# Attention and ternary feed-forward layer on eight cores: inputs in long rows, and the values of the second batch made inside the first attention units

## The chip, the cores and the metric

The kernel runs on the 8 cores of one Trainium2 chip. Each core takes 2 of the 16 batch rows and all weights; no core speaks to another. The metric is the device time of the slowest core in microseconds (us), the median over several executions. Each core has TensorE (PE, matrix products; its weight loads are listed as PEld), VectorE (DVE), ScalarE (ACT), GpSimd (POOL), SyncE (SP, which here issues nearly all transfers), and 16 DMA engines. The engines run their own instruction streams and wait for each other on semaphores.

## The reference

Cross-attention, then a feed-forward with ternary weights, each with a residual:

```python
x = x + xattn(layernorm(x), ctx, ctx, mask, Wq, bq, Wk, bk, Wv, bv, Wo, bo)   # 16 heads of 32
x = x + ffn(layernorm(x), w_gate, w_up, w_down)

def weight_quant(w):                    # ternary: -1, 0, 1 times the mean magnitude
    scale = 1.0 / clip(mean(abs(w)), 1e-05)
    return clip(round(w * scale), -1.0, 1.0) / scale
def act_quant(x):
    scale = 127.0 / clip(max(abs(x), axis=-1), 1e-05)
    return clip(round(x * scale), -128.0, 127.0) / scale
def bitlinear(x, w): return einsum('bsi,oi->bso', act_quant(x), weight_quant(w))
def ffn(x): return bitlinear(silu(bitlinear(x, w_gate)) * bitlinear(x, w_up), w_down)
```

x is (16, 224, 512), ctx (16, 750, 512), gate and up (2048, 512), down (512, 2048), all float32. Keys whose mask is 0 are left out. The mask is 1 only in the padded tail, so the kernel first counts the ones ahead of the last window of 192 keys and, where there are none, works on that window alone (the fast phase, which is the one that runs).

## The kernel before

A core has 448 tokens in four tiles of 112 rows, and 2 x 192 keys in four half windows of 96. The order on each engine is written out by hand in `fast_phase`; nothing is scheduled by a program.

Start. `first_loads` issues the mask's row and the first two blocks of 128 input rows of the key weights and the context (`load_keys`), each a transfer of its own. All engines then branch on the flag. `next_loads` issues x in two transfers, blocks 2 and 3 of the keys, wq, biases, mask, bv and wv; after it come gate in four parts, bo, up in four parts, wo, and down, whose part k waits until gate's part k is ternary (it takes its raw buffer). TensorE multiplies the key blocks as they come (`pe_keys`), turns the normalised x (`turn`), and makes queries (`pe_queries`, 4).

Scores stage. For 8 pairs (batch, four heads), in the order of SCORES, TensorE writes scores to banks 0 to 3 and VectorE takes their largest values (`largest`), which free the banks for the next pair. Between the scores stand the values of the four half windows j (`pe_values`, pV[j] in bank 4 + j, two of four k per slot, then all of j = 3), which VectorE adds bv to (`values`). j = 0 and 1 are batch 0, j = 2 and 3 batch 1. VectorE also makes the mean magnitude of gate (`tern.mean`) and two of gate's four parts ternary here. Then the maxima are split in three bf16 parts (`parts`), turned by TensorE (`turn_maxima`) and copied (`place_maxima`).

Units. For 8 units n (batch n // 4, heads 4g to 4g + 3) TensorE makes turned scores, ScalarE exponentials (two), TensorE weighs the values (`weigh`) and VectorE normalises (`normalise`: a reciprocal and a product). TensorE is one unit ahead with its scores. In between, VectorE does gate's last two parts and the mean of up ahead of normalisation 0, and a part of up after each of normalisations 0 to 3; ScalarE sums the magnitudes of down; TensorE projects tile 0 after weighing 4 and tile 1 after weighing 5. Each projection waits for the normalised output of its batch (`o_taken` 4 or 8).

The totals of magnitudes (`total_of(m)`) are four columns of bank 6, which is pV[2] as well. In the scores stage TensorE therefore waits once, at i = 6, for `mean_chain` 1, the first reading of gate's totals, ahead of values 2; up's total comes later. Turning waits for all four `v_taken`, and so does the first weighing.

The feed-forward (`pe_main`, `act_main`, `dve_main`) follows and is not touched, but for where its small buffers lie: the normalised and rounded x are in the context's buffer, the turned output of attention (`oT`) in wv's.

## Time and profile before

| | us |
|---|---|
| median of 3 runs (172.88 to 174.47) | 173.06 |
| the profiled execution, whole | 171.42 |
| its span on the slowest core (7), first to last instruction | 166.8 |
| spans of the eight cores | 165.1 to 166.8 |

Busy over the span, core 7: TensorE 140.9 us (84%), VectorE 108.4 (65%), ScalarE 80.5 (48%), GpSimd 10.0 (6%). The DMA engines are busy in the first 60 us and again near 70, and move 20.05 MB. All times below are us from the span's start on core 7. "Idle before" is time in which the engine did nothing ahead of an instruction, with what ended it; the granted clock (PEclk) is a share of 2.4 GHz, and 0.50 is 1.2 GHz. A float32 product of two operands shows as two records (passes) of matmul.

### The profile page before, as it was taken

The page shows a single profiled execution, that of the slowest core. Times are in us where ns is not written, and L with a number is a line of the kernel's source. Part 1 is how long each engine was busy: PE and PEld are TensorE (multiplying, and loading weights), DVE is VectorE, ACT ScalarE, POOL GpSimd, SP SyncE. Part 2 cuts the span into 40 slices and gives each one's busy share as a digit, 9 for nine tenths or more (in the row PEclk, how much of TensorE's full clock was granted, in tenths as well). Part 3 has the DMA queues.
Part 4 walks back from the last instruction along what each step waited for, and adds up shares of the span by engine and source line. Part 5 has one row for each costly group of instructions (what it writes and reads, how often), then busy time and mean ns, then how long its engine had stood idle before and what let it go on. Part 6 is the DMA issues. An engine that isn't in the chain of part 4 may idle for free.

```text
span 166.8 us, 2685 instructions; the slowest of 8 cores (165.1 to 166.8 us)
## 1 busy us (share of the span) xinstructions
PE 140.9 (84%) x1054; PEld 78.8 (47%) x1054; DVE 108.4 (65%) x205; ACT 80.5 (48%) x92; POOL 10.0 (6%) x20
## 2 busy tenths in 40 slices
PE   0795989999996684999899999699898998998680
PEld 0452644554443323555545465354454654664680
DVE  0017730444799848298998887949989889398420
ACT  6000221668965004449994173639793482673300
POOL 4001000006500000000001001001000100000000
PEclk9999999999999999659999999999999999999879
DMA  4899999999999830690000000000000001001102
GB/s 116 184 255 294 246 322 350 336 241 337 354 331 290 263 128 0 173 306 33 0 4 0 0 4 0 0 0 0 0 4 0 2 0 55 4 2 53 52 5 64
DMA packets 7538, 20.05 MB, mean 120 GB/s; under 512 B 665, under 2 KB 1409, under 8 KB 6498
## 3 DMA queue, kind: packets, MB, share of 16 engines
q1 hardware_dynamic: 7394, 19.73, 39.2%
q8 instruction: 9, 0.15, 0.4%
q10 hardware_dynamic: 128, 0.11, 0.2%
q14 instruction: 7, 0.06, 0.1%
HBM read 18.92 MB, written 0.92 MB: 119 GB/s over the span
## 4 chain that ended last, share of the span: by engine, by line
PE 53%; DVE 22%; issue 7%; ACT 6%; DMA 5%; SPq 1%; DVEq 0%; ACTq 0%
PE banks L781 8%; PE banks L258 7%; PE banks L804 7%; PE banks L236 7%; DMA ctx_or_x_kept<-in_ctx 5%; PE banks L871 4%; PE banks L853 3%; PE banks L790 3%; PE banks L303 3%; PE banks L875 3%; DVE raw_kept L381 3%; DVE rs_kept L741 3%; ACT raw_kept L317 2%; PE banks L829 2%; PE banks L290 2%
## 5 line engine op out<-in xcount | busy, mean ns | idle before, releaser
L762 ACT ACTIVATE turning_kept<-banks,mcol_kept 96x896 f32<-96x896 f32 x16 | 15.2, 998 | 23.2 <-PE banks L856 23.2
L717 DVE TENSOR_REDUCE mx_kept<-banks 112x8 f32<-112x1536 f32 x8 | 14.1, 1757 | 10.9 <-PE banks L829 10.9
L790 PE MATMUL banks<-ctx_or_x_kept,shared_kept 128*128 128x384 f32 x32 | 13.5, 580 | 7.1 <-DMA ctx_or_x_kept<-in_ctx 7.1
L258 PE MATMUL banks<-gate_bf_kept,ctx_or_x_kept 128*112 128x512 bf16 x64 | 16.6, 381 | 1.2 <-DVE raw_kept L381 1.2
L258 PE MATMUL banks<-up_bf_kept,ctx_or_x_kept 128*112 128x512 bf16 x64 | 16.4, 379 | 0.0
L741 DVE RECIPROCAL rs_kept<-banks 128x224 f32<-128x224 f32 x8 | 12.4, 1554 | 5.6 <-PE banks L875 5.6
L236 PE MATMUL banks<-wo_kept,wv_or_o_kept 128*112 128x512 f32 x32 | 14.7, 601 | 1.5 <-issue 1.4
L317 ACT ACTIVATE raw_kept<-banks,m_gu 112x512 f32<-112x512 f32 x16 | 10.9, 683 | 10.0 <-PE banks L258 9.8
L804 PE MATMUL banks<-wv_or_o_kept,ctx_or_x_kept 128*96 128x512 f32 x32 | 15.2, 607 | 0.0
L381 DVE TENSOR_TENSOR raw_kept<-raw_kept,banks 112x512 f32<-112x512 f32 x16 | 10.9, 682 | 4.6 <-ACT raw_kept L317 4.4
L781 PE MATMUL banks<-turning_kept,shared_kept 128*128 128x448 f32 x32 | 13.1, 551 | 0.8 <-ACT turning_kept L748 0.8
L338 ACT ACTIVATE raw_kept<-raw_kept,m_hs 112x1024 int16<-112x1024 f32 x7 | 8.0, 1143 | 11.3 <-DVE m_hs L400 11.3
L790 PEld LDWEIGHTS banks<-ctx_or_x_kept,shared_kept 128*128 128x128 f32 x32 | 7.1, 230 | 12.4 <-DMA shared_kept<-in_wk 7.6
L853 PE MATMUL banks<-qT_kept,kT_kept 32*96 32x224 f32 x128 | 9.8, 396 | 3.3 <-ACT turning_kept L762 2.8
L290 PE MATMUL banks<-shared_kept,raw_kept 128*112 128x512 bf16 x48 | 10.9, 380 | 0.4 <-DVE raw_kept L412 0.4
L258 PEld LDWEIGHTS banks<-up_bf_kept,ctx_or_x_kept 128*112 128x112 bf16 x64 | 8.3, 130 | 5.5
L258 PEld LDWEIGHTS banks<-gate_bf_kept,ctx_or_x_kept 128*112 128x112 bf16 x64 | 7.7, 130 | 6.8 <-DVE raw_kept L381 1.6
L385 DVE TENSOR_REDUCE m_hmax<-raw_kept 112x1 f32<-112x512 f32 x16 | 10.6, 681 | 0.3
L748 ACT ACTIVATE turning_kept<-banks 128x448 f32<-128x448 f32 x4 | 2.0, 543 | 17.3 <-PE banks L770 17.3
L236 PEld LDWEIGHTS banks<-wo_kept,wv_or_o_kept 128*112 128x112 f32 x32 | 5.3, 176 | 9.1 <-issue 9.1
L871 PE MATMUL banks<-turning_kept,v_kept 96*32 96x224 f32 x128 | 9.0, 406 | 0.0
L101 ACT ACTIVATE up_bf_kept<-raw_kept 128x2048 bf16<-128x2048 f32 x4 | 7.6, 1911 | 2.6 <-DMA raw_kept<-in_up 2.5
(105 smaller groups left out, 206.9 us busy)
## 6 DMA issues: line engine op xcount, KB each, us to landing
raw_kept<-in_gate SPq DMA_DIRECT2D x4, 1024.0 KB, 18.1
raw_kept<-in_up SPq DMA_DIRECT2D x4, 1024.0 KB, 28.2
raw_kept<-in_down SPq DMA_DIRECT2D x4, 1024.0 KB, 8.4
shared_kept<-in_wk SPq DMA_DIRECT2D x4, 256.0 KB, 6.4
shared_kept<-in_wq SPq DMA_DIRECT2D x1, 1024.0 KB, 11.0
wv_or_o_kept<-in_wv SPq DMA_DIRECT2D x1, 1024.0 KB, 12.8
wo_kept<-in_wo SPq DMA_DIRECT2D x1, 1024.0 KB, 34.7
x_kept<-in_x SPq DMA_DIRECT2D x2, 448.0 KB, 7.5
```

Source lines behind the costliest of these rows:

```text
L236: ins = self.nc.tensor.matmul(self.pX[0:QT, :], self.c["oT"][:, k, t * QT:(t + 1) * QT], self.c["wo"][:, k, :], start=(k == 0), stop=(k == ...
L258: ins = self.nc.tensor.matmul(pout[n % 2][0:QT, :], self.xqT[t % 2][:, k, :], w[:, k, n * 512:(n + 1) * 512], start=(k == 0), stop=(k == K ...
L290: ins = self.nc.tensor.matmul(self.pD[0:QT, :], self.hqT[:, k, :], self.c["down"][:, k, :], start=(k == 0), stop=(k == IC - 1))
L317: self.nc.scalar.activation(self.sl[n % 2], self.pG[n % 2][0:QT, :], ACT.Silu, scale=self.gu[t][:, 0:1]).then_inc(self.sl_ready, 1)
L381: self.nc.vector.tensor_tensor(self.h[:, n * 512:(n + 1) * 512], self.sl[n % 2], self.pU[n % 2][0:QT, :], ALU.mult).then_inc(self.h_ready, 1)
L741: nc.vector.reciprocal(c["rs"][:, n % 2, :], self.pO[n % 2][:, SQ:2 * SQ]).then_inc(self.inverted, 1)
L762: self.nc.scalar.activation(self.c["p"][n % 2][:, half], self.pE[:, :, half * SQ:(half + 1) * SQ], ACT.Exp, scale=SCALE, bias=self.c["mcol ...
L781: ins = self.nc.tensor.matmul(self.pQ[m][:, 0:TOK], self.c["wq"][:, k, m * P:(m + 1) * P], self.c["xT"][:, k, :], start=(k == 0), stop=(k ...
L790: ins = self.nc.tensor.matmul(self.pK[m][:, 0:KEYS], self.c["wk"][:, k, m * P:(m + 1) * P], self.c["ctxT"][:, k, :], start=(k == 0), stop= ...
L804: ins = self.nc.tensor.matmul(self.pV[j][0:CH, :], self.c["ctxT"][:, k, j * CH:(j + 1) * CH], self.c["wv"][:, k, :], start=(k == 0), stop= ...
L853: self.nc.tensor.matmul(self.pE[:, j, half * SQ:(half + 1) * SQ], c["kT"][rows_of(j), g, at:at + CH], c["qT"][rows_of(j), g, b * SQ:(b + 1 ...
L871: self.nc.tensor.matmul(out[rows_of(j), 0:SQ], c["v"][:, 2 * b + half, at:at + HD], c["p"][n % 2][:, half, j, :], start=(half == 0), stop= ...
```

## The change

What it does:

- The host lays wq, wv, wo, x and the three feed-forward weights out by partition, so that one partition's data of a transfer is one run: 8 KB for wq, wv, wo and a part of down (four pieces of 2 KB before), 4 KB for x (two of 2 KB). Parts of gate and up are 8 KB a row as before, but now 32 KB apart in memory. Weights and context of a key block are one tensor with rows of 3584 B (2048 and 1536 before, in two transfers).
- Three key blocks are issued ahead of the branch in place of two; SyncE issues four transfers fewer.
- The values of batch 1 (j = 2, 3) leave the scores stage. TensorE makes half of j = 2 after the scores of unit 0, half after those of unit 1, and half of j = 3 after each of weighings 1 and 2. VectorE adds bv to j = 2 after normalisation 1 and to j = 3 after normalisation 3.
- Ahead of values 2 TensorE waits for `mean_chain` 4 (up's mean) behind up's total. Turning and the first weighing wait for two `v_taken`, weighing 4 for four.
- oT gets a buffer of its own (wv is needed longer), the context lies among the keys' weights, the magnitudes are written to a scrap tile `junk` and no longer to the ternary weights' place, and the feed-forward's x buffers lie in wq's tail.

```diff
     def first_loads(self, sp):
-        for k in range(2):
+        for k in range(3):
             self.load_keys(sp, k)
...
     def load_keys(self, sp, k):
-        sp.dma_start(c["wk"][:, k, :], d["wk"][k * P:(k + 1) * P, :]).then_inc(self.wk_loaded[k], 16)
-        sp.dma_start(c["ctxT"][:, k, :], d["ctx"][0, k * P:(k + 1) * P, :]).then_inc(self.ctx_loaded[k], 16)
+        sp.dma_start(c["kc"][:, k, :], d["kc"][k]).then_inc(self.ctx_loaded[k], 16)
...
     def next_loads(self, sp):
-        for b in range(B):
-            self.load_x(sp, b)
-        for k in range(2, KC):
-            self.load_keys(sp, k)
-        sp.dma_start(c["wq"], d["wq"].rearrange("(c p) n -> p c n", p=P)).then_inc(self.wq_loaded, 16)
+        self.load_x(sp, 0)
+        self.load_x(sp, 1)
+        self.load_keys(sp, 3)
+        sp.dma_start(c["wq"], d["wq"].rearrange("p (c n) -> p c n", c=KC)).then_inc(self.wq_loaded, 16)
...
     def load(self, sp, m, k):                         # gate, up, down
-        rows = self.d[FFN_WEIGHTS[m]].rearrange("(a p) n -> p a n", p=P)
-        a = rows.shape[1] // CHUNKS
-        sp.dma_start(self.raw(m, k).rearrange("p (a n) -> p a n", a=a),
-                     rows[:, k * a:(k + 1) * a]).then_inc(self.loaded[m][k], 16)
+        sp.dma_start(self.raw(m, k), self.d[FFN_WEIGHTS[m]][:, k * CF:(k + 1) * CF]).then_inc(self.loaded[m][k], 16)
...
     def turn_maxima(self, pe, b):
         if b == 0:
-            pe.wait_ge(self.v_taken, 2 * B)
+            pe.wait_ge(self.v_taken, 2 * B if self.general else B)
...
     def weigh(self, pe, n):
-        if n == 0:
-            pe.wait_ge(self.v_taken, 2 * B)
+        if n % QUADS == 0:
+            pe.wait_ge(self.v_taken, 2 * (b + 1))
...
         @block.vector
-                if i >= 3 and i % 2 == 1:
+                if i in (3, 5):
                     p.values(dve, i // 2 - 1)
...
             p.parts(dve, 1, 8)
-            p.values(dve, 3)
             p.place_maxima(dve)
...
                 p.normalise(dve, n)
+                if n in (1, 3):
+                    p.values(dve, 2 + n // 2)
                 if n < CHUNKS:
                     tern.ternary(dve, 1, n)
...
         @block.tensor
                 p.scores(pe, i, *SCORES[i])
-                if i == 6:
-                    pe.wait_ge(tern.mean_chain, 1)
-                p.pe_values(pe, (i - 2) // 2, (0, 1) if i % 2 == 0 else (2, 3))
+                if i < 6:
+                    p.pe_values(pe, (i - 2) // 2, (0, 1) if i % 2 == 0 else (2, 3))
                 if i == 4:
                     tern.total(pe, 0)
-            p.pe_values(pe, 3, (0, 1, 2, 3))
...
                 if n == 0:
                     tern.total(pe, 1)
+                    pe.wait_ge(tern.mean_chain, 4)
+                if n in (0, 1):
+                    p.pe_values(pe, 2, (2 * n, 2 * n + 1))
                 if n > 0:
                     p.weigh(pe, n - 1)
                     ffn.pe_early(pe, n - 1)
+                if n in (2, 3):
+                    p.pe_values(pe, 3, (2 * n - 4, 2 * n - 3))
...
+    def by_rows(w):
+        return np.ascontiguousarray(w.reshape(-1, P, w.shape[1]).transpose(1, 0, 2).reshape(P, -1))
```

The order on TensorE from the last two scores to the second unit's scores, before. In these rows L824 and L829 are scores, L804 values, L840 the turning, L853 and L856 a unit's scores, L109 up's total:

```order
L829 MATMUL banks<-kT_kept,qT_kept 112x192 x8
L804 MATMUL banks<-wv_or_o_kept,ctx_or_x_kept 96x512 x2
L824 MATMUL banks<-mbias_kept,ones_bf_kept 112x384 x4
L829 MATMUL banks<-kT_kept,qT_kept 112x192 x8
L804 MATMUL banks<-wv_or_o_kept,ctx_or_x_kept 96x512 x6
L840 MATMUL banks<-ident_bf_kept,mxs_kept 128x112 x4
L853 MATMUL banks<-qT_kept,kT_kept 96x224 x4
L856 MATMUL banks<-nmT_kept,pick_kept 96x224 x4
L853 MATMUL banks<-qT_kept,kT_kept 96x224 x4
L856 MATMUL banks<-nmT_kept,pick_kept 96x224 x4
L109 MATMUL banks<-part_kept,ones_kept 128x4
L853 MATMUL banks<-qT_kept,kT_kept 96x224 x4
```

The same place in the changed kernel, from the last scores (L818, L823), with values now L798, the turning L834, a unit's scores L847 and L850, the total L106:

```order
L823 MATMUL banks<-kT_kept,qT_kept 112x192 x8
L818 MATMUL banks<-mbias_kept,ones_bf_kept 112x384 x4
L823 MATMUL banks<-kT_kept,qT_kept 112x192 x8
L834 MATMUL banks<-ident_bf_kept,mxs_kept 128x112 x4
L847 MATMUL banks<-qT_kept,kT_kept 96x224 x4
L850 MATMUL banks<-nmT_kept,pick_kept 96x224 x4
L847 MATMUL banks<-qT_kept,kT_kept 96x224 x4
L850 MATMUL banks<-nmT_kept,pick_kept 96x224 x4
L106 MATMUL banks<-part_kept,ones_kept 128x4
L798 MATMUL banks<-wv_or_o_kept,shared_kept 96x512 x2
L847 MATMUL banks<-qT_kept,kT_kept 96x224 x4
```

The eight products of batch 1's values are gone from between and behind the last scores, and the first two stand between up's total and the second unit's scores. (A product is two passes in the trace.)

On VectorE, from the third to the fifth normalisation, before (L741 and L743 normalise, L137 and L140 make a part of up ternary):

```order
L741 RECIPROCAL rs_kept<-banks 128x224
L743 TENSOR_TENSOR wv_or_o_kept<-banks,rs_kept 128x224
L137 TENSOR_SCALAR up_bf_kept<-raw_kept,winv_kept 128x2048
L140 TENSOR_SCALAR up_bf_kept<-up_bf_kept 128x2048
L741 RECIPROCAL rs_kept<-banks 128x224
L743 TENSOR_TENSOR wv_or_o_kept<-banks,rs_kept 128x224
L137 TENSOR_SCALAR up_bf_kept<-raw_kept,winv_kept 128x2048
```

And in the changed kernel (L736, L738 normalise, L134, L137 ternary, L707 adds bv to values):

```order
L736 RECIPROCAL rs_kept<-banks 128x224
L738 TENSOR_TENSOR o_turned_kept<-banks,rs_kept 128x224
L134 TENSOR_SCALAR up_bf_kept<-raw_kept,winv_kept 128x2048
L137 TENSOR_SCALAR up_bf_kept<-up_bf_kept 128x2048
L736 RECIPROCAL rs_kept<-banks 128x224
L738 TENSOR_TENSOR o_turned_kept<-banks,rs_kept 128x224
L707 TENSOR_TENSOR v_kept<-banks,bv_kept 96x512
L134 TENSOR_SCALAR up_bf_kept<-raw_kept,winv_kept 128x2048
```

The addition to values 3 now stands behind the fourth normalisation, that of values 2 behind the second; before both stood in and behind the scores stage.

## Rows read from the trace of the kernel before

**Rows 1.** Chain of waits of core 7: start, us, what
```profile
6.47 8.42 DMA ctx_or_x_kept<-in_ctx
...
22.91 3.25 PE banks L781 x8
...
104.18 1.36 issue
```

**Rows 2.** Timeline, start: start, us, engine line op out<-in xcount [idle before]
```profile
5.07 7.95 PE L790 MATMUL banks<-ctx_or_x_kept,shared_kept 128*128 128x384 f32 x16 [5.07 <-DMA ctx_or_x_kept<-in_ctx]
9.68 0.34 PEld L790 LDWEIGHTS banks<-ctx_or_x_kept,shared_kept 128*128 128x128 f32 x1 [0.30 <-issue]
10.27 2.13 PEld L790 LDWEIGHTS banks<-ctx_or_x_kept,shared_kept 128*128 128x128 f32 x7 [0.26 <-issue]
13.88 1.29 DVE L669 BATCH_NORM_STATS2 stats_kept<-x_kept 112x6 f32<-112x512 f32 x2 [0.79 <-DMA x_kept<-in_x]
17.74 1.03 PE L770 MATMUL banks<-ident_kept,turning_kept 112*128 112x112 f32 x8
```

**Rows 3.** Timeline, end of the scores stage to the mean of up
```profile
51.12 1.91 ACT L101 ACTIVATE up_bf_kept<-raw_kept 128x2048 bf16<-128x2048 f32 x1 [0.66 <-DMA raw_kept<-in_up]
55.55 0.38 PE L824 MATMUL banks<-mbias_kept,ones_bf_kept 1*112 1x384 bf16 x4 [1.27 <-DVE mx_kept L717]
56.50 5.39 PE L804 MATMUL banks<-wv_or_o_kept,ctx_or_x_kept 128*96 128x512 f32 x12
56.64 1.76 DVE L717 TENSOR_REDUCE mx_kept<-banks 112x8 f32<-112x1536 f32 x1 [0.41 <-PE banks L829]
62.77 0.38 PE L840 MATMUL banks<-ident_bf_kept,mxs_kept 112*128 112x112 bf16 x4 [0.87 <-DVE v_kept L712]
63.19 0.39 DVE L735 COPY nmT_kept<-banks 128x448 bf16<-128x448 bf16 x1 [0.57 <-PE banks L840]
67.53 0.15 DVE L117 TENSOR_SCALAR wmean_kept<-wsum_kept 128x1 f32<-128x1 f32 x1
```

**Rows 4.** Timeline, attention units
```profile
66.83 0.64 PE L853 MATMUL banks<-qT_kept,kT_kept 32*96 32x224 f32 x8 [1.68 <-ACT turning_kept L762]
70.90 1.08 PE L853 MATMUL banks<-qT_kept,kT_kept 32*96 32x224 f32 x8
71.02 1.56 DVE L741 RECIPROCAL rs_kept<-banks 128x224 f32<-128x224 f32 x1 [3.14 <-PE banks L875]
73.03 1.72 PE L871 MATMUL banks<-turning_kept,v_kept 96*32 96x224 f32 x16
75.66 0.63 PE L853 MATMUL banks<-qT_kept,kT_kept 32*96 32x224 f32 x8
75.80 1.56 DVE L741 RECIPROCAL rs_kept<-banks 128x224 f32<-128x224 f32 x1 [0.88 <-PE banks L875]
76.79 0.96 PE L871 MATMUL banks<-turning_kept,v_kept 96*32 96x224 f32 x16
79.63 1.55 DVE L741 RECIPROCAL rs_kept<-banks 128x224 f32<-128x224 f32 x1
83.67 0.96 PE L871 MATMUL banks<-turning_kept,v_kept 96*32 96x224 f32 x16
85.56 3.66 PE L236 MATMUL banks<-wo_kept,wv_or_o_kept 128*112 128x512 f32 x8 [0.17 <-DVE wv_or_o_kept L743]
```

**Rows 5.** Busy by stretch: us, PE, PEld, DVE, ACT, POOL, PEclk, DMA share, GB/s
```profile
5.00:15.00 10.00, 7.95 (x16) 4.19 (x17) 2.40 (x4) 0.00 (x0) 0.00 (x0) 1.00 0.87 243
58.50:59.00 0.50, 0.50 (x2) 0.16 (x1) 0.50 (x1) 0.00 (x0) 0.00 (x0) 1.00 1.05 410
61.90:66.80 4.90, 1.90 (x30) 1.36 (x30) 4.23 (x6) 1.90 (x2) 0.00 (x0) 1.00 0.00 0
68.50:75.00 6.50, 6.50 (x76) 3.50 (x72) 3.84 (x4) 3.33 (x5) 0.00 (x0) 0.50 0.95 297
157.00:160.00 3.00, 3.00 (x17) 3.00 (x16) 0.00 (x0) 0.00 (x0) 0.00 (x0) 0.50 0.25 76
```

More of the change, by code:

```diff
@@ L576, in __init__ @@
         self.x_loaded = [sem(f"x_loaded{b}") for b in range(B)]
-        self.wk_loaded, self.ctx_loaded = ([sem(f"{n}{k}") for k in range(KC)] for n in ("wk_loaded", "ctx_loaded"))
+        self.ctx_loaded = [sem(f"ctx_loaded{k}") for k in range(KC)]
         self.row_loaded, self.counted, self.flagged, self.constant = sem("row_loaded"), sem("counted"), sem("flagged"), sem("constant")
@@ L1225, in build @@
         keep("part", [P, 3, CHUNKS], F32)
+        keep("junk", [P, CF], BF16)
         keep("x", [QT, TILES * H], F32)
@@ L1230, in build @@
         keep("v", [CH, 2 * B, H], F32)
-        keep("shared", [P, 2 * KC * H], F32)
-        c["wq"], c["wk"] = (c["shared"][:, i * KC * H:(i + 1) * KC * H].rearrange("p (c n) -> p c n", c=KC) for i in range(2))
-        c["down"] = c["shared"][:].bitcast(BF16).rearrange("p (a n) -> p a n", a=IC)
+        keep("shared", [P, KC * (2 * H + KEYS)], F32)
+        c["kc"] = c["shared"][:, 0:KC * (H + KEYS)].rearrange("p (c n) -> p c n", c=KC)
+        c["wk"], c["ctxT"] = c["kc"][:, :, 0:H], c["kc"][:, :, H:H + KEYS]
+        c["wq"] = c["shared"][:, KC * (H + KEYS):].rearrange("p (c n) -> p c n", c=KC)
+        c["down"] = c["shared"][:, 0:2 * KC * H].bitcast(BF16).rearrange("p (a n) -> p a n", a=IC)
+        c["late_x"] = c["shared"][:, 2 * KC * H:]
         keep("turning", [P, TILES * H + KC * TOK], F32)
@@ L1304 @@
         windows = np.stack([ctx[:, s:s + WIN].transpose(2, 0, 1).reshape(H, KEYS) for s in STARTS])
-        maps.append({"in_x": np.ascontiguousarray(a["x"][rows].reshape(TOK, H)), "in_ctx": np.ascontiguousarray(windows),
+        x = a["x"][rows].reshape(TILES, QT, H).transpose(1, 0, 2).reshape(QT, TILES * H)
+        kc = np.concatenate([a["wk"].reshape(KC, P, H), windows[0].reshape(KC, P, KEYS)], axis=2)
+        maps.append({"in_x": np.ascontiguousarray(x), "in_ctx": np.ascontiguousarray(windows), "in_kc": np.ascontiguousarray(kc),
                      "in_mask": np.ascontiguousarray(a["mask"][rows]), **{"in_" + n: v for n, v in shared.items()}})
```

36 lines of the change are left out of this document (16 added, 20 removed).

## Prediction, made before the changed kernel was run

> **What bounds the kernel now.** I read the page first, then the chain of waits, then the timeline stretch by stretch. On the page TensorE is busy 84% of the span and VectorE 65%; of the chain 53% lies on TensorE, 22% on VectorE, and only 5% on a transfer, near the start. Three stretches matter here. (a) Start: TensorE runs the keys of blocks 0 and 1 from 5.07 to 13.0 and stands for 2 us until the context of block 2 is there, which SyncE issues only after the branch (6.47 + 8.42 = 14.89 in the chain, [rows 1]). The transposes of the normalised x begin at 17.74, 3.85 us after the last of x came at 13.88 [rows 2]; keys 3, two more transposes and their placing lead to the queries at 22.91 [rows 1], 5.2 us later. (b) Scores: TensorE and VectorE alternate (TensorE waits 1.27 us for the maxima ahead of the last scores), and at the end twelve passes of batch 1's values (5.39 us) and their addition on VectorE (0.87 with the way there and back) stand ahead of turning the maxima at 62.77 [rows 3]. (c) Units 0 to 3: VectorE goes normalise, ternary, normalise, ternary with a period of 3.83 us (75.80, 79.63), and the projection of the first tile starts at 85.56, when the fourth normalisation is done [rows 4]. From there TensorE is nearly full up to the one gap of 1.36 us at 104.18 [rows 1], which is itself VectorE's eighth normalisation behind TensorE's weighings; so a shift of 85.56 goes through to the end.
>
> **The change, part by part.**
>
> *Start.* Three key blocks (weights and context in one row of 3584 B) are issued before the branch in place of two. TensorE can run keys 2 straight after 13.0, 2.7 us, so until 15.7. The transposes then start at 15.7 or 3.85 us after x is whole, whichever is later: at most 17.74 − 15.7 = 2.0 us are won. When is x whole? It now has 2.29 MB in and ahead of it instead of 1.83. From 5 to 15 us the engines moved 243 GB/s [rows 5]; from 2.2 us, about the first byte, that gives 11.6 and the full 2.0. But before, the same reckoning gave 9.8 where x came at 13.88, a lag of 4.1; kept whole it gives 15.7 and loses 1.8. Fewer, longer rows should shorten the lag, and the gap in issue before the branch is filled, so I take 13.0, that is a gain of **0.9**, with 1.8 lost and 2.0 won as the ends. All up to the scores is TensorE's own work and moves along.
>
> *Other transfers.* Rows of gate and up stay 8 KB. The last part of up came 0.66 us after ScalarE was free for it, at 51.12 [rows 3], and its sum is read in the first unit, then at about 59: some 6 us of cover after ScalarE's 1.9. wo, down and the biases come even earlier relative to their use. All this I cost at nothing, as the scrap tile of the magnitudes (same instruction, other address) and the output's own buffer.
>
> The Trainium skill (Perfetto Trace Analysis, DMA Optimizations) says that batching pieces of under 2 KB into 4 or 8 KB can raise throughput greatly. By that rule the start would win its full 2.0, 1.1 more than I take. The trace agrees only in part: from 5 to 15 us rows of 1.5 and 2 KB moved 243 GB/s, but 2 KB rows of down moved 410 at 58.5 to 59.0 [rows 5].
>
> *Scores.* Before, from the end of the last maximum (56.64 + 1.76 = 58.40) it took 4.37 us to turning. Now only the parts follow (four small instructions, 0.77), so they end at 59.2 where the values ended at 62.6, and placing ends at 60.0 where it ended at 63.58 [rows 3]. **3.6** won. But TensorE loses its filler: it now stands ahead of the last scores not for 1.27 but for that and the 1.96 of the values that stood there (four passes, in step with 12 in 5.39), 3.2 us, and 2.7 us behind them.
>
> *The new wait.* Values of batch 1 go to the bank that holds the totals of up's magnitudes, so TensorE now waits, right after the first unit's scores, for the mean of up. On VectorE that mean stands behind two ternary steps of gate and ended 4.1 us after placing (63.58 to 67.68) [rows 3]. TensorE is done with the scores 1.3 us after placing and with the total 0.3 later, so it stands 2.5 us. Behind the wait are queued four passes of values, the second unit's scores, four more passes and the first weighing; VectorE's first normalisation and ScalarE's second exponentials wait for those. Before, the second unit's scores started at 66.83 [rows 4], and the weighing right behind them, with no values ahead. With both gains the wait ends at 67.68 − 0.9 − 3.6 = 63.2.
>
> *The clock.* Before, after little work from 61.9 to 66.8 (1.9 of 4.9 us), TensorE was granted 0.50, which is 1.2 GHz, until about 75, when the pace of its passes doubled [rows 4, 5]. Now there is less work over a longer time (3.1 of some 12 us), so I take it that the clock is down from the last scores on. A unit's scores took 1.13 us at 2.4 GHz (75.66 to 76.79) and 2.13 at 1.2 (70.90 to 73.03), a weighing 1.72 at 2.4 (from 83.67 to 0.17 before 85.56) [rows 4]. The last scores (0.95) then take 0.8 longer, and the wait ends at 64.0. How fast does the clock return? At the start a weight load took 0.34 us with 0.30 idle behind it until 10.27, and 2.13 for seven after, 5.2 us after TensorE began at 5.07 [rows 2]; in the units it took 8.2 us from 66.83 [rows 4]. I take 5.1, as at the start: 69.1. Four passes of values take 1.9 us at 2.4 GHz [rows 3]; no row has them at 1.2. Bounds are 1.9 (no loss) and twice that, 3.8; the scores' ratio of 1.88 gives 3.6 and the keys' (0.64 us a pass until 10.27, then eight in 2.75) 3.45, of which I take the latter, as keys are products of the same kind. So: values to 67.45, scores to 69.35 (1.65 us do 77% at 1.2 GHz, the rest 0.26), values to 71.25, weighing to **73.0**. There the first normalisation starts, at 71.02 before [rows 4].
>
> *Units 0 to 3.* From 73.0 TensorE has three more scores (3 × 1.13), three weighings (3 × 1.72) and the other eight passes of values (2 × 1.9): 12.35 us, so the fourth weighing ends at 85.35. VectorE alone would start normalisation 3 after 3 × 3.83 + 0.6 (the addition of values 2), at 85.1: TensorE is last, by 0.25. Normalisation 3 takes 2.0, then come values 3, 0.65; only then may the fifth weighing run, 1.72, and it stands ahead of the projection: 85.35 + 2.0 + 0.65 + 1.72 = 89.7. Before, the fifth weighing (83.67) ran beside normalisation 3 [rows 4] and cost nothing.
>
> **The sum** is 89.7 − 85.56 = +4.2. Behind it order and work are as before. The profiled execution had a span of 166.8 and took 171.42, so it would take 175.6; it lies 1.64 under the median of 173.06, so the median predicted is 173.06 + 4.2 = 177.2.
>
> **Rivals.** *The clock holds or returns at once*, no measurable difference, 17 in 100: the wait ends at 63.2, weighing 0 at 63.2 + 1.9 + 1.13 + 1.9 + 1.72 = 69.85, the projection at 69.85 + 16.7 = 86.6, so +1.0: 174.1. For it: values fill places where TensorE stood in the units. Against: the gaps ahead of them are longer than those that lowered the clock before. *Faster*, 6 in 100, also by the clock: this profile has a second stretch at 1.2 GHz, 157 to 160 [rows 5], under down's last products. If the changed kernel has neither stretch, and the start wins 2.0, the projection starts at 85.5 and about 1.5 us come back at the end: 171.5. The point of decision is a first normalisation at 67.2 or sooner, thus a wait over by 60.6 with the clock at 2.4; the sum has 64.0. *The rows' new places cost*, 13 in 100: x behind more keys at its old lag loses 1.8 in place of 0.9 won, 179.9. In the same case: gate's and up's rows of 8 KB now start 32 KB apart, where a part was one run of a megabyte; at half the rate the last of up would come near 77 and the new wait end past it, over 190, of which I hold 1 in 100.
>
> **How the numbers follow.** The forecast has 64 in 100: +2.9 to +5.4, its own range, from a clock that returns 3.4 to 8.2 us after work resumes. The range reaches below into the clock rival (173.6) and above half way into the late x (179.6). About 1% (1.7 us) is what a measurement of this kernel can tell from no change. Faster: 0.06. Within 1%: 0.17, the clock rival. Slower: 0.77, the forecast and the late x.
>
> **What would show it.** Right, if keys 2 run without a gap and the queries start near 22; if placing of the maxima ends near 59; if TensorE stands 2 to 3 us after the first unit's scores until the mean of up, with a granted clock of 0.50 there and some us beyond; if the first normalisation starts at 71 to 74, and the fifth weighing follows values 3 and ends at a projection near 90. Wrong, if the clock reads 1.00 from 55 to 70, if the mean of up is there before the first unit's scores end, or if x comes so early or late that the queries start below 20.9 or above 23.

## The result, and the profile after

The changed kernel takes 177.95 us (median; 176.73 to 178.60) against 173.70 for the kernel before, measured beside it: a ratio of 1.028, 95% interval 1.023 to 1.033. The profiled execution took 178.60, with a span of 173.9 us on its slowest core, core 3.

| | before | after |
|---|---|---|
| span, slowest core (median of eight) | 166.8 (165.5) | 173.9 (170.9) |
| granted clock, mean over the span, by core | 0.969 to 0.979 | 0.939 to 0.952 |
| DMA packets | 7538 | 4050 |
| VectorE idle ahead of the eight normalisations, in all | 5.6 | 11.0 |

From the page of the changed kernel: the granted clock in 40 slices, the packets, and three groups of part 5 (normalisations, values, and ScalarE's sums of the weights' magnitudes; the last number is the idle time ahead of the group).

```profile
PEclk9999789999999555599999999999999999999999
...
DMA packets 4050, 20.05 MB, mean 115 GB/s; under 512 B 601, under 2 KB 833, under 8 KB 2114
...
L736 DVE RECIPROCAL rs_kept<-banks 128x224 f32<-128x224 f32 x8 | 12.4, 1555 | 11.0 <-PE banks L869 11.0
L798 PE MATMUL banks<-wv_or_o_kept,shared_kept 128*96 128x512 f32 x32 | 17.5, 675 | 1.4 <-DVE wmean_kept L114 1.4
...
L98 ACT ACTIVATE junk_kept<-raw_kept 128x2048 bf16<-128x2048 f32 x12 | 22.9, 1906 | 0.2
```

The clock row shows two places: a dip in the fifth and sixth slices, about 20 us, which was not there before, and four slices at half from about 57 to 74 us. ScalarE idled 0.2 us ahead of its twelve sums of gate, up and down, so the rows of gate and up that now lie 32 KB apart did not arrive late; the case that the prediction held at 1 in 100 did not come.

**The start.** Timeline of core 3 (start, us, engine, line, operation; what ended the idle time before it); these rows answer to [rows 2].

```profile
5.24 10.00 PE L784 MATMUL banks<-shared_kept 128*128 128x384 f32 x24 [5.24 <-DMA shared_kept<-in_kc]
19.16 1.44 PE L765 MATMUL banks<-ident_kept,turning_kept 112*128 112x112 f32 x8 [3.92 <-DVE turning_kept L682]
20.39 4.03 PE L784 MATMUL banks<-shared_kept 128*128 128x384 f32 x8
25.97 1.36 PE L776 MATMUL banks<-turning_kept,shared_kept 128*128 128x448 f32 x3 [0.78 <-ACT turning_kept L743]
```

```profile
13.09 1.29 DVE L664 BATCH_NORM_STATS2 stats_kept<-x_kept 112x6 f32<-112x512 f32 x2 [9.13 <-DMA x_kept<-in_x]
15.30 1.29 DVE L664 BATCH_NORM_STATS2 stats_kept<-x_kept 112x6 f32<-112x512 f32 x2 [0.92 <-DMA x_kept<-in_x]
```

Keys 2 does run without a gap, to 15.24. But x is whole only at 15.30 (13.88 before), so TensorE stands 3.92 us until the first transposes, and the next products run at half clock: keys 3 takes 4.03 us, and the queries start at 25.97 instead of 22.91.

**From the last scores to the first normalisation**, the same core; these rows answer to [rows 3] and the first ones of [rows 4].

```profile
58.60 0.57 PE L818 MATMUL banks<-mbias_kept,ones_bf_kept 1*112 1x384 bf16 x4 [3.15 <-DVE mx_kept L712]
58.94 1.52 PE L823 MATMUL banks<-kT_kept,qT_kept 32*112 32x192 f32 x16
63.16 0.37 PE L834 MATMUL banks<-ident_bf_kept,mxs_kept 112*128 112x112 bf16 x2 [2.40 <-DVE mxs_kept L726]
64.01 1.08 PE L847 MATMUL banks<-qT_kept,kT_kept 32*96 32x224 f32 x8 [0.48 <-DVE nmT_kept L730]
66.13 0.59 PE L106 MATMUL banks<-part_kept,ones_kept 128*128 128x4 f32 x2
68.11 3.73 PE L798 MATMUL banks<-wv_or_o_kept,shared_kept 128*96 128x512 f32 x4 [1.39 <-DVE wmean_kept L114]
71.77 1.08 PE L847 MATMUL banks<-qT_kept,kT_kept 32*96 32x224 f32 x8
73.89 2.07 PE L798 MATMUL banks<-wv_or_o_kept,shared_kept 128*96 128x512 f32 x4
```

TensorE waits 3.15 us for the maxima ahead of the last scores, whose sixteen passes (L823) then take 1.52 in place of 0.85, and 2.40 ahead of the second turning. It waits 1.39 us for the mean of up; the four passes behind take 3.73, the four after the second unit's scores 2.07. By stretch (us, busy time of PE, PEld, DVE, ACT, POOL, granted clock, DMA share, GB/s):

```profile
5.00:15.00 10.00, 9.77 (x24) 5.46 (x24) 1.29 (x2) 0.00 (x0) 0.00 (x0) 1.00 1.00 242
...
57.00:61.00 4.00, 2.15 (x22) 1.48 (x22) 2.65 (x6) 0.00 (x0) 0.00 (x0) 0.51 0.75 264
61.00:66.80 5.80, 3.08 (x28) 1.96 (x28) 5.20 (x9) 0.55 (x1) 0.00 (x0) 0.50 0.00 1
157.00:160.00 3.00, 3.00 (x18) 1.79 (x16) 2.57 (x5) 1.94 (x3) 0.00 (x0) 1.00 0.25 76
```

The clock falls to half, 1.2 GHz, at 57.1, while TensorE stands ahead of the last scores, and comes back at 74.2. Under down's last products at 157 to 160 us it now reads 1.00 (0.50 before, [rows 5]). From 5 to 15 us the transfers run at the rate of before, 242 GB/s.

**Units 0 to 3 and the projection:**

```profile
77.68 1.56 DVE L736 RECIPROCAL rs_kept<-banks 128x224 f32<-128x224 f32 x1 [9.43 <-PE banks L869]
...
89.81 1.56 DVE L736 RECIPROCAL rs_kept<-banks 128x224 f32<-128x224 f32 x1
91.40 0.39 DVE L738 TENSOR_TENSOR o_turned_kept<-banks,rs_kept 128x224 f32<-128x224 f32 x1
91.71 0.68 DVE L707 TENSOR_TENSOR v_kept<-banks,bv_kept 96x512 f32<-96x512 f32 x1
```

```profile
88.80 0.94 PE L869 MATMUL banks<-turning_kept,ones_kept 96*32 96x224 f32 x16
...
92.53 0.96 PE L865 MATMUL banks<-turning_kept,v_kept 96*32 96x224 f32 x16 [1.24 <-DVE v_kept L707]
93.28 0.97 PE L869 MATMUL banks<-turning_kept,ones_kept 96*32 96x224 f32 x16
94.18 1.11 PE L233 MATMUL banks<-wo_kept,o_turned_kept 128*112 128x512 f32 x2
```

The fifth weighing waits for values 3 and stands ahead of the projection, which starts at 94.18; before it started at 85.56 [rows 4].

**One core is a sample of one.** The table has the median over the eight cores of each kernel's profile: the start of the last statistics of x, the start of the queries, on how many cores the clock dips at the start, then the length of three stretches: queries to the placing of the maxima, placing to the first normalisation, from there to the first projection. "Half" is the time at half clock between 50 and 80 us, from core to core. Ratios are to the kernel before, measured beside each, with their 95% interval. The experiments are described below. Executions in which one die ran longer at a lower clock are left out of the ratios but not of the times in the table; without them the times are 174.74 for e3, 168.19 for e10 and 174.58 for e12, and move by less than 0.5 in the others.

| kernel | x | queries | early dips | to placing | to norm. | to proj. | half | us | ratio |
|---|---|---|---|---|---|---|---|---|---|
| before | 13.2 | 22.2 | 0 | 40.28 | 8.63 | 13.70 | 3.4–6.9 | 173.70 | |
| after | 13.9 | 22.9 | 2 | 37.59 | 13.13 | 16.51 | 13.6–17.1 | 177.95 | 1.028 (1.023–1.033) |
| e1 | 14.2 | 24.0 | 5 | 40.28 | 9.04 | 14.21 | 3.4–10.2 | 173.83 | 1.008 (1.001–1.014) |
| e2 | 12.3 | 22.3 | 2 | 37.60 | 13.12 | 16.50 | 13.6–17.1 | 178.03 | 1.037 (1.025–1.050) |
| e3 | 14.1 | 23.2 | 1 | 36.67 | 11.25 | 16.51 | 0 | 176.72 | 1.026 (1.009–1.043) |
| e4 | 13.7 | 23.5 | 3 | 37.59 | 12.41 | 16.50 | 13.6–17.1 | 178.04 | 1.032 (1.022–1.042) |
| e5 | 13.1 | 22.4 | 3 | 37.33 | 8.83 | 16.08 | 6.8–10.2 | 172.81 | 0.992 (0.989–0.996) |
| e6 | 13.3 | 22.4 | 3 | 37.33 | 8.82 | 16.50 | 6.8–10.3 | 173.62 | 0.996 (0.992–1.000) |
| e7 | 12.1 | 21.3 | 1 | 40.27 | 9.05 | 14.34 | 3.4–10.3 | 173.71 | 0.996 (0.991–1.001) |
| e8 | 12.6 | 22.1 | 2 | 36.67 | 11.25 | 16.51 | 0 | 175.10 | 1.005 (1.000–1.010) |
| e9 | 12.4 | 22.1 | 0 | 37.33 | 8.25 | 15.09 | 0–3.5 | 169.57 | 0.983 (0.977–0.990) |
| e10 | 12.8 | 22.1 | 1 | 37.34 | 6.62 | 15.09 | 0 | 168.97 | 0.976 (0.968–0.984) |
| e11 | 12.7 | 21.9 | 0 | 37.33 | 8.25 | 15.09 | 0–3.5 | 168.65 | 0.977 (0.971–0.984) |
| e12 | 13.8 | 22.9 | 1 | 37.59 | 10.68 | 16.50 | 10.2–13.7 | 175.24 | 1.018 (1.005–1.030) |

The stretch from the queries to the placing repeats within 0.03 us over the cores of a profile. What varies from core to core is x, and whether the clock dips behind it: from x to the queries it is 9.0 us on most cores of the changed kernel and 10.7 on the two with a dip.

### The profile page after: what moved, and what is told of

It is laid out like the page before. It is cut to its first block, busy times and chain, and to the rows that moved or that the text cites. A ratio compares the mean times of both kernels' runs of the same rounds, so it can differ in the third digit from the quotient of the medians.

```text
span 173.9 us, 2677 instructions; the slowest of 8 cores (169.7 to 173.9 us)
## 1 busy us (share of the span) xinstructions
PE 142.4 (82%) x1054; PEld 79.0 (45%) x1054; DVE 108.7 (63%) x205; ACT 80.8 (46%) x92; POOL 10.0 (6%) x20
## 2 busy tenths in 40 slices
DMA packets 4050, 20.05 MB, mean 115 GB/s; under 512 B 601, under 2 KB 833, under 8 KB 2114
## 4 chain that ended last, share of the span: by engine, by line
PE 48%; DVE 28%; issue 6%; DMA 5%; ACT 5%; SPq 1%; POOL 1%; DVEq 0%; ACTq 0%; POOLq 0%
PE banks L776 7%; PE banks L255 7%; PE banks L798 7%; PE banks L233 6%; DMA x_kept<-in_x 5%; DVE rs_kept L736 4%; DVE mx_kept L712 3%; DVE gate_bf_kept L134 3%; DVE raw_kept L378 3%; PE banks L865 3%; PE banks L823 3%; ACT raw_kept L314 2%; PE banks L869 2%; PE banks L784 2%; PE banks L300 2%
## 5 line engine op out<-in xcount | busy, mean ns | idle before, releaser
L98 ACT ACTIVATE junk_kept<-raw_kept 128x2048 bf16<-128x2048 f32 x12 | 22.9, 1906 | 0.2
L712 DVE TENSOR_REDUCE mx_kept<-banks 112x8 f32<-112x1536 f32 x8 | 14.1, 1757 | 11.8 <-PE banks L823 11.8
L736 DVE RECIPROCAL rs_kept<-banks 128x224 f32<-128x224 f32 x8 | 12.4, 1555 | 11.0 <-PE banks L869 11.0
L798 PE MATMUL banks<-wv_or_o_kept,shared_kept 128*96 128x512 f32 x32 | 17.5, 675 | 1.4 <-DVE wmean_kept L114 1.4
L784 PE MATMUL banks<-shared_kept 128*128 128x384 f32 x32 | 14.0, 604 | 5.2 <-DMA shared_kept<-in_kc 5.2
L255 PE MATMUL banks<-gate_bf_kept,shared_kept 128*112 128x512 bf16 x64 | 16.6, 381 | 1.2 <-DVE raw_kept L378 1.2
L255 PE MATMUL banks<-up_bf_kept,shared_kept 128*112 128x512 bf16 x64 | 16.4, 379 | 0.0
L233 PE MATMUL banks<-wo_kept,o_turned_kept 128*112 128x512 f32 x32 | 14.7, 602 | 1.4 <-issue 1.4
L776 PE MATMUL banks<-turning_kept,shared_kept 128*128 128x448 f32 x32 | 13.1, 551 | 0.8 <-ACT turning_kept L743 0.8
L784 PEld LDWEIGHTS banks<-shared_kept 128*128 128x128 f32 x32 | 7.6, 245 | 10.6 <-DMA shared_kept<-in_kc 5.2
L847 PE MATMUL banks<-qT_kept,kT_kept 32*96 32x224 f32 x128 | 10.7, 426 | 0.8 <-DVE nmT_kept L730 0.5
L743 ACT ACTIVATE turning_kept<-banks 128x448 f32<-128x448 f32 x4 | 2.1, 544 | 20.0 <-PE banks L765 20.0
L255 PEld LDWEIGHTS banks<-up_bf_kept,shared_kept 128*112 128x112 bf16 x64 | 8.3, 130 | 5.5
L255 PEld LDWEIGHTS banks<-gate_bf_kept,shared_kept 128*112 128x112 bf16 x64 | 7.7, 130 | 6.8 <-DVE raw_kept L378 1.6
L233 PEld LDWEIGHTS banks<-wo_kept,o_turned_kept 128*112 128x112 f32 x32 | 5.3, 176 | 8.9 <-issue 8.9
L798 PEld LDWEIGHTS banks<-wv_or_o_kept,shared_kept 128*96 128x96 f32 x32 | 5.1, 180 | 8.5 <-issue 7.0
## 6 DMA issues: line engine op xcount, KB each, us to landing
wv_or_o_kept<-in_wv SPq DMA_DIRECT2D x1, 1024.0 KB, 12.6
```

What stands on the lines that cost most here:

```text
L98: self.nc.scalar.activation(self.c["junk"][:], self.raw(m, k), ACT.Abs, accum_out=self.c["part"][:, m, k:k + 1]).then_inc(self.summed, 1)
L233: ins = self.nc.tensor.matmul(self.pX[0:QT, :], self.c["oT"][:, k, t * QT:(t + 1) * QT], self.c["wo"][:, k, :], start=(k == 0), stop=(k == ...
L255: ins = self.nc.tensor.matmul(pout[n % 2][0:QT, :], self.xqT[t % 2][:, k, :], w[:, k, n * 512:(n + 1) * 512], start=(k == 0), stop=(k == K ...
L712: self.nc.vector.tensor_reduce(out, self.pS.rearrange("q j (a k) -> q j a k", a=2), AX.X, ALU.max, negate=True).then_inc(self.max_done, 1)
L736: nc.vector.reciprocal(c["rs"][:, n % 2, :], self.pO[n % 2][:, SQ:2 * SQ]).then_inc(self.inverted, 1)
L776: ins = self.nc.tensor.matmul(self.pQ[m][:, 0:TOK], self.c["wq"][:, k, m * P:(m + 1) * P], self.c["xT"][:, k, :], start=(k == 0), stop=(k ...
```

## The experiments

**The layout alone (e1).** The changed kernel's inputs, transfers and buffers, with the order of the kernel before on TensorE and VectorE.

> The changed kernel with the old order of the values on TensorE and VectorE: only the transfers and the buffers differ from before. Theory A (the move of the values costs nearly everything): within 1% of before, 173 to 175 us, placing of the maxima within 1 us of before. Theory B (the slowest core pays at the start, where x came at 15.3 and the queries began at 25.97 in place of 22.91): about 3 us slower than before, 176 to 177, and the queries of the slowest core start 2 to 3 us later than before.

Measured: 0.8% slower, which is little, but clear of none by its interval. x is whole at 14.2 us (13.2 before, and 12.3 in e2, which ran on the same chip); five cores dip at the start. On the slowest core:

```profile
14.30 1.29 DVE L664 BATCH_NORM_STATS2 stats_kept<-x_kept 112x6 f32<-112x512 f32 x2 [0.38 <-DMA x_kept<-in_x]
```

```profile
18.16 1.03 PE L765 MATMUL banks<-ident_kept,turning_kept 112*128 112x112 f32 x8 [2.51 <-DVE turning_kept L682]
19.03 4.45 PE L784 MATMUL banks<-shared_kept 128*128 128x384 f32 x8
```

The layout gains nothing at the start; it loses.

**The move of the values alone (e2),** on the kernel before.

> The kernel before with the new order of the values and the output's own buffer, and the transfers as before. Theory A: slower than before by 4 us or a little more, 177 to 179; the queries start at about 22 to 23, placing ends near 60, TensorE stands for the mean of up after the first unit's scores, the granted clock is 0.50 from about 55 to 70, and the projection starts 4 to 5 us later. Theory B: slower by 1 to 2 us only.

Measured: 3.7% slower, with the changed kernel's stretches to a hundredth (37.60, 13.12, 16.50). The times of e2 and of the changed kernel (178.03 and 177.95) agree, so the move explains the whole cost; that the 0.8% of e1 comes on top does not show.

**Filler (e3).** In the changed kernel, two products whose result nothing reads stand behind each of the last two scores and behind up's total:

```
+                if i >= 6:
+                    p.fill(pe)
...
+                    p.fill(pe)
                     pe.wait_ge(tern.mean_chain, 4)
```

> The changed kernel with three idle places of TensorE filled: two extra products each (four passes, 1.9 us) behind the scores 6 and 7 and behind up's total, written to a bank that nobody reads then. They lie in TensorE's standing time, so they cost nothing by themselves. If the half clock is what costs (my step on the clock), the granted clock stays at 1.00 through the first two units and the time falls by about 3 us against the changed kernel, to about 175. If the clock does not matter and the wait for the mean does, it stays within 1 us of the changed kernel, 177 to 179.

Measured: 174.74 us (176.72 in the table), 3.2 under the changed kernel and as expected for the clock, but from two executions only, and the interval of the ratio spans 3%. The clock in the stretches is plain (slowest core, 4):

```profile
57.00:61.00 4.00, 3.01 (x26) 1.51 (x26) 3.41 (x8) 0.00 (x0) 0.00 (x0) 1.00 0.74 262
61.00:66.80 5.80, 3.96 (x33) 1.96 (x34) 5.02 (x11) 1.90 (x2) 0.00 (x0) 1.00 0.11 14
```

The low clock costs 37.59 − 36.67 = 0.92 us in the scores and 13.13 − 11.25 = 1.88 up to the first normalisation, 2.8 in all. The wait for the mean is not shorter for that. The filler behind up's total (L805) takes up 1.94 us of it on the slowest core, and TensorE stands another 0.79, so from the filler's start it is 2.7 us until values 2 may run:

```profile
63.70 1.94 PE L805 MATMUL banks<-wv_or_o_kept,shared_kept 128*96 128x512 f32 x4
66.42 1.96 PE L798 MATMUL banks<-wv_or_o_kept,shared_kept 128*96 128x512 f32 x4 [0.79 <-DVE wmean_kept L114]
```

**The mean of up first (e4),** ahead of the last two ternary steps of gate, so that the bank comes free earlier:

```
+                    tern.mean(dve, 1)
                     tern.ternary(dve, 0, 2)
                     tern.ternary(dve, 0, 3)
-                    tern.mean(dve, 1)
```

> The changed kernel with the mean of up ahead of gate's last two ternary steps on VectorE. TensorE's wait behind the first unit's scores falls from about 2.5 to about 0.5 us; the clock is low by then all the same. If the wait costs what I reckoned, the first normalisation starts 1.5 to 2.5 us earlier, and the time is 1.5 to 2.5 us below the changed kernel, about 176. If the wait is covered by the low clock (which would return no earlier), the gain is under 1 us.

Measured: the wait falls from 1.39 to 0.44 us and the stretch to the first normalisation from 13.13 to 12.41; in the time (178.04) this does not show. Up's total runs at half clock as well (its row below is 0.59 long, 0.39 at full clock) and is itself late.

```profile
65.96 0.59 PE L106 MATMUL banks<-part_kept,ones_kept 128*128 128x4 f32 x2
66.99 3.73 PE L798 MATMUL banks<-wv_or_o_kept,shared_kept 128*96 128x512 f32 x4 [0.44 <-DVE wmean_kept L114]
```

**Keep values 2 in the scores stage (e5, e6).** On the kernel before, values 2 stay between the last scores (so the bank is free in time and TensorE has its filler); only values 3 go into the units, in e5 behind weighings 0 and 1, added behind normalisation 2; in e6 as in the changed kernel.

```
-                if i in (3, 5):
+                if i in (3, 5, 7):
                     p.values(dve, i // 2 - 1)
...
-                if n in (2, 3):
-                    p.pe_values(pe, 3, (2 * n - 4, 2 * n - 3))
+                if n in (1, 2):
+                    p.pe_values(pe, 3, (2 * n - 2, 2 * n - 1))
```

> Only half of batch 1's values is moved: j = 2 stays in the scores stage (where its last four passes run beside VectorE's last maximum), j = 3 is made behind weighings 0 and 1 and added behind normalisation 2; transfers as before. There is no wait for the mean of up, the low clock begins no earlier than before, and no weighing waits for an addition. Theory A (wait, clock and fifth weighing are the cost, and the shorter scores stage is a true gain): placing ends near 60.7 in place of 63.6, the projection starts near 82.5 to 83.5, and the time is 2 to 3 us below before, 170.5 to 171.5. If units 0 to 3 give back whatever the scores stage wins, because TensorE has the passes there in any case: 173 to 174.

> As e5, but j = 3 stands where the change puts it: behind weighings 1 and 2, and added behind normalisation 3, so that the fifth weighing waits for the addition and stands ahead of the projection. Theory A prices that at the weighing's 1.72 us and whatever TensorE's later end adds: 1.5 to 2.4 us slower than e5, 172 to 173.5. If the fifth weighing's place does not matter: the same as e5.

Measured: e5 is 0.8% faster than before; for e6 it is 0.4%, with an interval that touches no change. The scores stage keeps nearly all of its gain (37.33), and the first normalisation comes 8.8 us after the placing, as before. Behind it the two lose time in different places (medians over the cores, us):

| kernel | normalisation 0 to 3 | normalisation 3 to the projection |
|---|---|---|
| before | 11.45 | 2.16 |
| after | 12.13 | 4.38 |
| e6 | 12.12 | 4.38 |
| e5 | 13.75 | 2.32 |
| e9 | 12.90 | 2.19 |

In e6 and in the changed kernel, the late addition of values 3, for which TensorE stands 1.24 us, and the fifth weighing behind it cost 2.2 us behind normalisation 3. In e5 that is gone, but the eight passes of values 3 behind the first two weighings make the stretch ahead of it 2.3 longer than before. So e5 is only 0.42 us better than e6 in the whole stretch, though the late addition costs 2.2 where it stands. The times differ by 0.8, of which part lies at the end of the span (below, behind the projection).

**x ahead of the third key block (e7),** in the layout of the changed kernel with the order of before:

```
-        for k in range(3):
+        for k in range(2):
             self.load_keys(sp, k)
...
+        self.load_keys(sp, 2)
         self.load_keys(sp, 3)
```

> The layout alone (as e1_layout_only), but with two key blocks ahead of the branch and x ahead of the other two, as in the kernel before: long rows stay, the order of the transfers goes back. If the third key block ahead of x is what made x late in e1 (x from 13.1 to 14.6, where before had 12.5 to 13.9), x comes at 11.5 to 13 and the queries start at 21 to 22.5, without a stretch at half clock near 19; time equal to before or up to 1 us below. If the long rows themselves slow x, it comes at 13 to 14.6 all the same, and the time stays at e1's 173.8.

Measured: x at 12.1 us, 2.1 sooner than in e1; 1.2% less than e1 by the two ratios, and level with the kernel before (0.991 to 1.001). e1 and e7 ran on different chips, each beside the kernel before. So the loss of e1 is the third block ahead of x.

**The moved values with filler, on the old transfers (e8),** that is e2 with the filler of e3.

> The move of the values alone (as e2_values_only), with the three idle places filled by two extra products each, as in e3_filler. It prices the low clock by itself: the granted clock stays at 1.00 from 10 to over 80, the first normalisation comes about 11 us behind placing in place of 13.1, the last scores are not slowed, and the time is 3 us below e2_values_only's 178.0, thus near 175, still 1 to 2 us above before for the wait and the fifth weighing.

Measured: 175.10 us, 2.9 under e2 (against the kernel before beside each, 1.3 and 4.4 us more), with the same 0.93 and 1.87 us in the two stretches as e3 against the changed kernel. So the low clock costs about 3 us in the time. The ratios, 1.037 and 1.005, would put it at 3 to 8 us by their intervals; the stretches, 2.8 in all, are the closer measure. What is left stands against a scores stage that is now 3.6 shorter: the first normalisation comes 2.6 us later, the projection 2.8 later behind it.

**Values 3 in the first gap (e9, e10, e11).** e9 is e5, with the first half of values 3 right behind up's total, where TensorE of e5 stood 1.68 us, the second half behind the first weighing, and the addition behind normalisation 1. e10 puts one product of filler ahead of the turning as well. e11 is e9 on the long rows, with x ahead as in e7.

```
                 if n == 0:
                     tern.total(pe, 1)
+                    p.pe_values(pe, 3, (0, 1))
...
+                if n == 1:
+                    p.pe_values(pe, 3, (2, 3))
```

> Transfers as before; values 0 to 2 as in e5, but the eight passes of values 3 stand at once: four right behind the total of up's magnitudes, where TensorE of e5 stood 1.68 us for the exponentials (60.76 to 62.43 on its slowest core), and four behind the first weighing; the addition stands behind the second normalisation. If a stand of TensorE there is what lowers the clock, the granted clock now stays 1.00 over the first units, the second unit's scores take 1.13 us instead of 2.13, the first normalisation starts some 2 us sooner than in e5, and VectorE's period of 3.83 us carries the rest: 169.5 to 171.5 us, about 2% under the kernel before. If the clock is lowered by what lies ahead (the stands around the placing of the maxima, 0.3 to 0.9 us each), the four passes run at the low clock, the second unit's scores wait 2 us for them, and the time is that of e5, 172.8, or up to 1 us more.

> e9 with one product (two passes, 0.98 us at 2.4 GHz) ahead of the turning of the maxima, whose result nothing reads (it goes to the bank of values 3, which the real product overwrites): it fills the 0.9 us in which TensorE waits for the rounded maxima. If the clock in e9 still falls in the first units, it should fall later or not at all here, and the time should be 1 to 2 us under that of e9; if e9 keeps its clock, this one takes the same time or 0.2 us more, as the product ends when the maxima are ready.

> The order of e9 on the transfers of the changed kernel (long rows, keys and context of a block in one transfer), with x issued ahead of the third key block, as in e7, which took 0.4% less than the kernel before. If the two gains add, this takes 0.3 to 0.7 us less than e9; if the start's stands of TensorE (3 to 4 us, with a stretch at 0.50 behind them on single cores) come back on the slowest core, it takes as long as e9 or up to 1 us more.

Measured: all three beat both kernels, by 1.7, 2.4 and 2.3% against the kernel before. In e9 three of eight cores keep the clock and have their first normalisation 6.6 us after the placing; the other five drop it for 3.4 us and have it at 8.3. In e10 all eight have 6.6. The first four passes of values 3 on the slowest core (6 in both), in e9 and then in e10:

```profile
62.62 3.57 PE L804 MATMUL banks<-wv_or_o_kept,ctx_or_x_kept 128*96 128x512 f32 x4
```

```profile
59.09 1.02 PE L810 MATMUL banks<-wv_or_o_kept,ctx_or_x_kept 128*96 128x512 f32 x2
60.13 0.26 PE L843 MATMUL banks<-ident_bf_kept,mxs_kept 112*128 112x112 bf16 x2
...
62.86 1.94 PE L804 MATMUL banks<-wv_or_o_kept,ctx_or_x_kept 128*96 128x512 f32 x4
```

One useless microsecond (L810), put where TensorE would have stood 0.9 us, saves 1.6 on the five cores that had dropped the clock. From 57 to 61 us on core 3, in e9 and then in e10:

```profile
57.00:61.00 4.00, 2.31 (x26) 1.22 (x27) 3.43 (x9) 0.00 (x0) 0.00 (x0) 0.89 0.67 244
```

```profile
57.00:61.00 4.00, 3.16 (x33) 1.43 (x31) 3.43 (x9) 0.00 (x0) 0.00 (x0) 1.00 0.67 232
```

The times of the three can't be told apart by their intervals, nor can the layout's share in e11; what the filler of e10 does is shown by the stretches. A part of the gain over the kernel before lies at the end of the span, where that kernel has a half-clock stretch of 3.4 us, which costs a core some 1.4 (below, behind the projection), on four of eight cores, and e9, e10 and e11 on none, one and two.

**The values in exchange (e12).** The changed kernel with values 3, whose bank holds no total, in the first two units and values 2 in the next two: the same work, without the wait for the mean.

```
                 if n in (0, 1):
-                    p.pe_values(pe, 2, (2 * n, 2 * n + 1))
+                    p.pe_values(pe, 3, (2 * n, 2 * n + 1))
```

> The changed kernel with the two halves of batch 1's values exchanged: values 3 (whose bank holds no total) stand where values 2 stood, in the first two units, and values 2 in the third and fourth, so that the first four passes wait for no mean of up. Work, transfers and the scores stage are those of the changed kernel. If the wait for the bank is what lowered the clock, the first normalisation starts 8.6 us after the placing (6.6 as e9 has it where its clock holds, and 1.96 for the other four passes) instead of 12.8 to 14.1, and the time is 173 to 174 us. If the clock is down already from the stands ahead of and behind the last scores, where the changed kernel has no values, then the four passes run at the low clock at once, the first normalisation comes 11.5 to 12.5 us after the placing, and the time is 176 to 177.5.

Measured: 174.58 us (175.24 in the table), between the two expectations, as are the 10.68 us to the first normalisation. The clock falls at the same place as in the changed kernel (the last scores take 1.54 us), but comes back sooner (slowest core, 7):

```profile
55.63 0.57 PE L818 MATMUL banks<-mbias_kept,ones_bf_kept 1*112 1x384 bf16 x4 [3.15 <-DVE mx_kept L712]
55.94 1.54 PE L823 MATMUL banks<-kT_kept,qT_kept 32*112 32x192 f32 x16
...
63.61 3.07 PE L798 MATMUL banks<-wv_or_o_kept,shared_kept 128*96 128x512 f32 x4
66.60 0.63 PE L847 MATMUL banks<-qT_kept,kT_kept 32*96 32x224 f32 x8
```

So the stands in the emptied scores stage lower the clock, and the new wait keeps it low for longer: it costs 13.13 − 10.68 = 2.45 us, more than the 1.39 that TensorE stands for it in the trace.

## Why the prediction was right, and where a step of it failed

It said 177.2 (173.6 to 179.6), slower; 177.95 was measured. As a difference it said +4.2, and 177.95 − 173.70 is +4.25; most of the 0.75 between the two times is that the kernel before took 173.70 here and 173.06 when the text was written. Agreement to 0.05 is partly luck: the steps below add up to +4.7, and the median span grew by 5.4 (165.5 to 170.9). Step by step, the changes it gave against the medians over eight cores:

| step | forecast | measured |
|---|---|---|
| start, up to the queries | −0.9 | +0.7 here; +1.1 over all profiles |
| scores stage, with the last scores at half clock | −3.6 + 0.8 | 37.59 − 40.28 = −2.7 |
| placing to the first normalisation | 13.5 | 13.13 |
| first normalisation to the projection | 16.7 | 16.51 |
| behind the projection | 0 | −0.6 |

*The start failed,* in sign. The step is the term that took the lag of x to shrink from 4.1 to 1.4 us because "fewer, longer rows should shorten the lag": x was to be whole 0.9 us sooner. In the five profiles with three blocks ahead of x (after, e1, e3, e4, e12) it is whole at 13.7 to 14.2 us; in the seven with the old transfers at 12.3 to 13.3; in the two with x ahead of block 2 at 12.1 and 12.7. The queries start at 22.9 to 24.0, at 22.1 to 22.4, and at 21.3 and 21.9. So x came 1.1 us later. By the text's own reckoning the third block's bytes alone cost 1.8 (11.6 − 9.8), so some 0.7 of lag did go, an estimate from these figures, where the text took 2.7. The true price lies between the 0.9 won and the 1.8 lost that the text had worked out, and nearer the loss, which is the rival of the late x. By the text's own sign of being wrong, queries above 23, four of the eight cores of the changed kernel fail it, core 3 with 25.97, though the median is 22.9. The Trainium skill (Perfetto Trace Analysis, DMA Optimizations) says that batching pieces under 2 KB can improve throughput dramatically; here the packets fell from 7538 to 4050, and the rate from 5 to 15 us stayed at 242 GB/s (243 before). What decided was the order of issue (e1 against e7).

*The scores stage* was right within 0.1, and so was the half clock under the last scores (it fell at 57.1 on core 3).

*The new wait and the clock.* The stretch as a whole is right within 0.4 (before, core 7 had 7.83 here and 14.54 up to the projection, the medians are 8.63 and 13.70, with the same sum). Of its parts, values at half clock took 3.73 where 3.45 was taken (the figures given for the 3.45, 0.64 us a pass and eight in 2.75, make 3.5 to 3.6); the scores behind ran at half clock in full on core 3, since the clock came back at 74.2, 6.1 us after work resumed at 68.11, not 5.1; and the wait was 1.39 us on core 3, not 2.5, since TensorE came to it late at half clock. The 5.1 came from the kernel's start, where the pace of the passes does double at 10.27, but the granted clock reads 1.00 all the while [rows 5]. The profile does not show that place as a return of the clock, so that it came within 1 us is luck in part. The ends of the range were not worked out well either: a return 3.4 us after work resumes, which none of the text's rows shows, gives +3.4 by its own steps, not +2.9, and 8.2 gives +5.6, not +5.4.

The runs price the two terms. The low clock costs 1.88 us with the wait there (e3); the wait costs 2.45 with the clock low (e12). With neither, the stretch would be some 8.6, an estimate from the 6.62 of e10 and the 1.96 of four more passes; from there the wait alone adds 2.6 (11.25 in e3) and the low clock alone 2.1 (10.68 in e12). As prices they nearly add, as in the text. In the trace they mix: at half clock TensorE stands for the mean for 1.39 us, at full clock for 2.7 (e3, filler included), and with the wait the clock comes back some 3.4 us later than without it. The text's clock rival, 69.85 for the first normalisation, puts it 11.15 behind the placing; e3 and e8 have 11.25.

*The fifth weighing* was right within 0.2 as a stretch: TensorE's fourth weighing ends at 89.74 and normalisation 3 starts at 89.81 on core 3, the tie that the sum had (85.35 against 85.1). From normalisation 3 to the projection the sum has 2.0 + 0.65 + 1.72 = 4.37; the median is 4.38, against 2.16 before. That is 2.2 of the 2.8 us; the rest is the addition of values 2, in VectorE's period of 4.41 in place of 3.82. But TensorE has little room for the passes either: with values 3 added sooner, the whole stretch is still 15.09 with four passes between the units (e9) and 16.08 with eight (e5).

*Behind the projection* the text said "order and work are as before". They were, but the clock was not: from the start of the projection to the end of the span it is 79.5 to 80.6 us on cores that show no separate half-clock stretch of 3.4 us between 152 and 165, and 81.2 to 82.2 on cores that do, in every kernel here and but for one core of e12. Before, four cores had one, core 7 among them; after, two, and not core 3. It is the gain that the rival "faster" named, come beside the loss. No run shows that the change causes it: e2, with the same order on the engines, has one on five cores, e6 on all eight, e5 on three, e9 on none. That the total came out so close is partly owed to this: the start was 1.6 to 2.0 us worse than forecast, the two stretches behind the placing 0.6 better, the tail 0.6.

## What to carry to other kernels

Work that fills an engine's waits looks like a cost in the order, and is free; before it is moved, ask what the engine does in the holes that it leaves, and what the granted clock reads there. Put moved work in the first measured gap (e9 used the 1.7 us in which TensorE waited for the exponentials), in a buffer that nobody else holds, and fill the last short stands if the clock still falls: in e10 one product whose result nothing reads kept the clock on all eight cores, where e9 kept it on three. A transfer that the critical path waits for goes ahead of others; longer rows did not make up for its place here (e1).

## What the runs showed of the hardware beyond that

The clock does not fall for long single stands only. In e9 TensorE was busy 2.31 of 4 us from 57 to 61 on core 3, with no stand there over 0.9 us (one of 1.26 ended at 54.7), and the clock fell at 60.1; on three cores it held with the same order, and in e10 (3.16 of 4 on core 3) on all eight. Once down it stayed so for 3.4 us in e9, 6.8 in e5 (10.2 on one core) and 13.6 to 17.1 in the changed kernel. The Trainium skill (Perfetto Trace Analysis, Matmul Optimizations) says that the matmul engine scales its power with utilisation and that matmuls should run back to back in batches. The trace agrees: four passes of values took 1.94 us in e10 and 3.57 in e9, with one product more ahead of them.

A stand at the start (3.92 us in the changed kernel, 2.51 in e1, on their slowest cores) had a half-clock stretch behind it too: keys 3 took 4.03 and 4.45 us. Its length alone does not decide: in e1 core 0 stood 2.39 us and the clock fell, core 2 stood 2.69 and it held. With the dip, 1.4 us of late x on core 3 (15.30 against 13.88) became 3.1 at its queries.
